# A four-layer graph network: the weight set-up ordered head by head, with one signal per head

## The diff under test

The loads of layer 1's weight and attention matrices alternate, head by head, and the two loads of a head raise one signal. TensorE transposes a head's weight and forms its first product, then goes on to the next head; each second product waits for the copy of its own head's first product. The copies follow that order. g1 is loaded, transposed and copied ahead of fc and g2. The cut diff:

```diff
-        wg_loaded, wa_loaded, wh_loaded, wf_loaded, w0_loaded, ws_loaded, wr_loaded = (
-            ctx.enter_context(nc.semaphore(f"w{n}_loaded")) for n in "gahf0sr")
+        wh_loaded, wf_loaded, w0_loaded, ws_loaded, wr_loaded = (
+            ctx.enter_context(nc.semaphore(f"w{n}_loaded")) for n in "hf0sr")
+        head_loaded = [ctx.enter_context(nc.semaphore(f"w_head{h}_loaded")) for h in range(HG)]
...
-        loads_f = whole((W.fc, "L1_gnn_fc_w"), (W.g2, "L1_gnn_g2_w"), (W.g1, "L1_gnn_g1_w"))
+        loads_f = whole((W.g1, "L1_gnn_g1_w"), (W.fc, "L1_gnn_fc_w"), (W.g2, "L1_gnn_g2_w"))
...
             pe.wait_ge(const_ready, 6)
-            pe.wait_ge(wg_loaded, 16 * len(loads_g))
+            r_done = []
             for h in range(HG):
+                pe.wait_ge(head_loaded[h], 32)
                 step(lambda b: pe_transpose_rows(pe, b, W.w[:, h, :, :], C.ident))
-            pe.wait_ge(wa_loaded, 16 * len(loads_a))
+                r_done.append(step(lambda b: mm_pairs(b, W.attn[:, h, :, :], lambda kc: W.w[:, h, kc, :])))
             for h in range(HG):
-                r_done = step(lambda b: mm_pairs(b, W.attn[:, h, :, :], lambda kc: W.w[:, h, kc, :]))
-            for h in range(HG):
-                step(lambda b: mm_pairs(b, W.w[:, h, :, :], lambda kc: W.r[:, h, kc, :]), needs=r_done)
+                step(lambda b: mm_pairs(b, W.w[:, h, :, :], lambda kc: W.r[:, h, kc, :]), needs=r_done[h])
...
             pe.wait_ge(wf_loaded, 16 * len(loads_f))
-            for src in (W.fc, W.g2, W.g1):
-                g1_done = step(lambda b: pe_transpose_rows(pe, b, src, C.ident))
+            g1_done = step(lambda b: pe_transpose_rows(pe, b, W.g1, C.ident))
+            for src in (W.fc, W.g2):
+                step(lambda b: pe_transpose_rows(pe, b, src, C.ident))
             step(lambda b: mm_pairs(b, W.fc, lambda kc: W.g1_t[:, kc, :]), needs=g1_done)
...
             for h in range(HG):
                 lower(G.w_t[h])
-            for h in range(HG):
                 copy(W.r[:, h, :, :])
...
+            copy(W.g1_t)
             lower(G.w_f)
             lower(G.w_g2)
-            copy(W.g1_t)
             lower(G.w_g)
...
             for h in range(HG):
-                high(h, G.w_t[h])
+                high(2 * h, G.w_t[h])
...
-            high(16, G.w_f)
-            high(17, G.w_g2)
+            high(17, G.w_f)
+            high(18, G.w_g2)
...
-            for dst, src in loads_g:
-                sp.dma_start(dst, src).then_inc(wg_loaded, 16)
-            for dst, src in loads_a:
-                sp.dma_start(dst, src).then_inc(wa_loaded, 16)
+            for h in range(HG):
+                for dst, src in (loads_g[h], loads_a[h]):
+                    sp.dma_start(dst, src).then_inc(head_loaded[h], 16)
```

## The computation

```python
def _L1_gnn_ref(h, adj, W, bW, attn, A_w, fc_w, g1_w, g2_w, gbias):
    Wh = jnp.einsum('bni,hoi->bhno', h, W) + bW[None, :, None, :]
    e = jnp.einsum('bhno,hop->bhnp', Wh, attn)
    scores = jnp.einsum('bhnp,bhmp->bhnm', e, Wh)
    A_mat = jnp.tanh(jnp.where(adj[:, None, :, :], scores, 0.0))
    hp = jax.nn.relu(jnp.einsum('bhnm,bhmo->bhno', A_mat, Wh))
    cat = jnp.transpose(hp, (0, 2, 1, 3)).reshape(hp.shape[0], hp.shape[2], -1)
    ha = cat @ A_w.T
    hf = h @ fc_w.T
    coeff = jax.nn.sigmoid(hf @ g1_w.T + ha @ g2_w.T + gbias)
    return hf * coeff + ha * (1.0 - coeff)

x = _layernorm(x + _L0_gnn_ref(x, adj, ...))
x = _layernorm(x + _L1_gnn_ref(x, adj, L1_gnn_W, L1_gnn_bW, L1_gnn_attn, ...))
x = _layernorm(x + _L2_gnn_ref(x, adj, ...))
x = _layernorm(x + _L3_gnn_ref(x, adj, ...))
```

## The kernel as it stood

| what | before |
|---|---|
| median of 3 runs | 2613.22 us (2611.3 to 2613.49) |
| the profiled execution | 2608.1 us, its span 2606.3 us |
| TensorE busy (PE) | 2537.0 us, 97% of the span |
| VectorE busy (DVE) | 1965.8 us, 75% |
| ScalarE busy (ACT) | 1389.6 us, 53% |
| GpSimd busy (POOL) | 918.4 us, 35% |
| mean granted TensorE clock | 0.989 |
| chain that ended last | PE 84%, DVE 7%, ACT 5% |

### One profiled run, no edit

How to read it: one execution, slowest core, us unless ns; L and a number is a source line. 1 busy time by engine, 2 the same in 40 slices (tenths; PEclk the granted TensorE clock), 3 DMA queues, 4 the chain that set the end, 5 groups by cost and what they waited for, 6 DMA issues and landing times.

```text
span 2606.3 us, 62634 instructions
## 1 busy us (share of the span) xinstructions
PE 2537.0 (97%) x21649; PEld 2259.9 (87%) x21649; DVE 1965.8 (75%) x6629; ACT 1389.6 (53%) x3893; POOL 918.4 (35%) x987
## 2 busy tenths in 40 slices
PE   8999999999999999999999999999999999999996
PEld 7888888898888898888898888898888898888885
DVE  3467777777777777777777777777777777877776
ACT  2355555645555655555655555655554555554653
POOL 2243333343333343323343323343323344323331
PEclk8999999999999999999999999999999999999998
DMA  5000000000000000000000000000000000000000
GB/s 147 5 9 17 14 16 2 15 15 15 13 15 2 15 15 15 15 13 2 15 15 15 15 13 2 15 15 15 15 13 2 15 15 15 15 13 3 16 6 9
DMA packets 61897, 40.37 MB, mean 15 GB/s; under 512 B 30480, under 2 KB 61456, under 8 KB 61840
## 3 DMA queue, kind: packets, MB, share of 16 engines
q1 hardware_dynamic: 61840, 39.62, 5.2%
HBM read 31.22 MB, written 8.39 MB: 15 GB/s over the span
## 4 chain that ended last, share of the span: by engine, by line
PE 84%; DVE 7%; ACT 5%; issue 2%; POOL 1%; DMA 0%; ACTq 0%; DVEq 0%; SPq 0%; POOLq 0%
PE bank L469 21%; PE bank L471 19%; PE bank L470 19%; PE bank L1438 4%; ACT arena L601 4%; PE bank L526 4%; PE bank L535 3%; PE bank L458 3%; PE bank L546 3%; PE bank L1428 3%; PE bank L1418 2%; PE bank L1449 2%; DVE b L1805 1%; DVE arena_r L637 1%; PE bank L958 1%
## 5 line engine op out<-in xcount | busy, mean ns | idle before, releaser
L400 POOL TENSOR_SCALAR l_ve<-l_mv 128x2 f32<-128x2 f32 x128 | 28.5, 223 | 1047.6 <-DVE l_mv L385 1045.4
L469 PE MATMUL bank<-arena_r 128*128 128x256 f32 x1024 | 308.3, 301 | 0.1
L471 PE MATMUL bank<-arena_r 128*128 128x256 f32 x1024 | 289.6, 283 | 0.0
L470 PE MATMUL bank<-arena_r 128*128 128x256 f32 x1024 | 289.1, 282 | 0.0
L1594 ACT ACTIVATE b<-b,s_sh 128x256 f32<-128x256 f32 x496 | 246.9, 502 | 36.4 <-DVE s_sh L642 36.4
L1869 POOL TENSOR_TENSOR arena_r<-a,arena_r 128x512 fp32r<-128x512 f32 x128 | 165.7, 1295 | 219.8 <-ACT arena_r L1530 217.6
L1864 POOL TENSOR_TENSOR arena_r<-a,arena_r 128x512 fp32r<-128x512 f32 x128 | 168.4, 1316 | 184.3 <-ACT arena_r L1536 181.9
L469 PEld LDWEIGHTS bank<-arena_r 128*128 128x128 f32 x1024 | 195.0, 190 | 39.9 <-issue 39.3
L1760 DVE SCALAR_TENSOR_TENSOR b<-bank,b 128x256 f32<-128x256 f32 x496 | 182.7, 419 | 36.6 <-ACT b L1594 24.7
L470 PEld LDWEIGHTS bank<-arena_r 128*128 128x128 f32 x1024 | 195.3, 191 | 0.0
L471 PEld LDWEIGHTS bank<-arena_r 128*128 128x128 f32 x1024 | 194.7, 190 | 0.0
(11 more groups left out here) (300 smaller groups left out, 9014.2 us busy)
## 6 DMA issues: line engine op xcount, KB each, us to landing
x_t_in<-in_x_t SPq DMA_DIRECT2D x32, 256.0 KB, 2.9
x_in<-in_x SPq DMA_DIRECT2D x32, 256.0 KB, 3.0
out<-x SPq DMA_DIRECT2D x32, 256.0 KB, 2.1
adj_a<-in_adj SPq DMA_DIRECT2D x32, 64.0 KB, 2.8
adj_t_in<-in_adj_t SPq DMA_DIRECT2D x32, 64.0 KB, 2.1
adj_b<-in_adj SPq DMA_DIRECT2D x32, 64.0 KB, 1.8
a<-in_L_gnn_W SPq DMA_DIRECT2D x4, 256.0 KB, 3.4
arena<-in_L_gnn_attn SPq DMA_DIRECT2D x4, 256.0 KB, 5.0
```

What stands on the lines that cost most here:

```text
L469: pe.matmul(out, w[0], x[0], start=first, stop=False)
L470: pe.matmul(out, w[0], x[1], start=False, stop=False)
L471: return pe.matmul(out, w[1], x[0], start=False, stop=last)
```

## Measured

New time over old: 0.997, so close to no change.

| | before | after |
|---|---|---|
| median of 7 executions each | 2612.46 us (2608.78 to 2614.64) | 2603.54 us (2602.6 to 2604.59) |
| the profiled execution | 2608.1 us, span 2606.3 us | 2603.54 us, span 2601.8 us |
| TensorE busy | 2537.0 us, 97% | 2537.7 us, 98% |
| mean granted clock of the profiled execution | 0.989 | 0.990 |

The ratio is 0.997 with a 95% interval of 0.996 to 0.998: 8.9 us less between the medians, but only 4.5 us between the spans of the two profiled executions.

What follows compares the result with a forecast made beforehand. TensorE was taken as the limiting engine. Waits of 2.5 + 0.75 + 1.2 = 4.45 us plus 1.2 us on average for the clock made some 5.7 us, for 2607.5 us, range 2603.5 to 2611.

Steps and rivals of the forecast that it cites:

- The direction: Whole kernel: faster by over 0.2% at chance 0.58, within 0.2% at 0.38, slower at 0.04.
- the three waits: Holes in TensorE's set-up chain: first loads 2.5 us, hand-over to second products 0.75, ahead of fc and g1 1.2; sum 4.45.
- the term for the clock: Product of fc and g1: with the clock at its upper level 1.8 us less, two chances in three, 1.2 us on average.
- The wait for the first loads: Start of TensorE: only the first weight and first attention matrix needed, start at 4.5 us, 2.5 us earlier than 7.04.
- gaps between the heads: First products: later heads' loads should be in before TensorE reaches them; the losing case had the early start bring gaps.
- The hand-over between first and second products: Second products: they need only the first head's copy, long done, not the copy at 17.52 us; 0.75 us saved.
- The copy of g1 ahead of two others: Ahead of the product of fc and g1: VectorE copies g1 two copies of 0.6 us earlier, 1.2 us saved.
- a way to lose: Set-up: early start brings gaps between heads, clock of 0.5 falls on denser products behind column products; over 7 us, giving 2616 us.

## Review

### Why the prediction was right, and where it was too small

The forecast was 2607.5 us (2603.5 to 2611), 5.7 us less than the 2613.22 us then known of the kernel before; measured were 2603.54 us, 8.9 us less than the 2612.46 us beside it, and 7.1 us less in a second measurement. The direction and the three waits held. The time lies inside the range by only 0.04 us (2604.11 us in the second measurement), so that it fell inside at all was partly luck: the term for the clock was too small. The milestones of the set-up, means of five traces of the kernel before and two of the changed kernel, show where the time came from:

| milestone, us | before | after | won so far | forecast |
|---|---|---|---|---|
| TensorE's first transpose | 7.15 | 4.27 | 2.9 | 2.5 |
| end of the second products | 26.01 | 22.17 | 3.8 | 3.25 |
| product of fc and g1 starts | 31.59 | 26.56 | 5.0 | 4.45 |
| first step of `w_map` | 39.42 | 32.50 | 6.9 | 5.65 |
| first store | 231.11 | 223.68 | 7.4 | 5.65 |
| span | 2608.84 | 2602.00 | 6.8 | 5.65 |

**The main cause, shown.** TensorE bounds the set-up as it bounds the loop, and the change took waits off it ahead of the loop: 5.0 us until the product of fc and g1 starts. From the first store on both kernels take the same, 2377.0 to 2379.1 us in every trace, so what is won in the set-up arrives at the end. With the start alone delayed, so that TensorE's first step waited for the first four loads again, the changed kernel took 2606.92 us against 2604.11 us on the same chip: the early start alone is worth 2.8 us. The other 4.3 us to the kernel before beside it (2611.21 us) are about what the two other waits (1.0 and 1.2 us) and the clock (1.9 to 2.4 us) come to.

**The wait for the first loads: forecast 2.5 us, measured 2.9.** TensorE now waits for two loads in place of four. The second load lands 2.9 us after its issue, less than the 3.4 us assumed. The forecast also feared gaps between the heads; none came, each head's two loads were in before TensorE reached it. TensorE begins slowly wherever it begins: in the changed kernel's two traces the first head's product took 3.41 and 3.08 us and the later ones 1.73. The transposes and first products together took 10.5 to 11.5 us in the five traces before and 10.7 and 11.3 us after, so on average nothing of the early start went back. The Trainium skill's "TensorE: Matmul & The Clock Gate", section "What's actually happening", says of the count of slow matmuls at a kernel's start that "it's run-variable", by how the start falls against the clock gate's own timing. The spread of these durations from trace to trace agrees with that.

**The hand-over between first and second products: forecast 0.75 us, measured 1.0.** The second products no longer wait for the last copy, and the wait is gone from the chain. Behind the wait they took 7.19 us, without it 6.92, and that 0.3 us is the difference.

**The copy of g1 ahead of two others: forecast 1.2 us, measured 1.2.** TensorE's idle time ahead of the product of fc and g1, the hole, went from 2.54 to 1.34 us. With the g1 part of the change alone the kernel took 2607.75 us against 2610.03 us beside it; with the head-by-head order alone 2604.59 us. The two differences, 2.3 and 5.4 us, add up to 7.7 us, near the whole, but each is known only to about 2 us.

**The clock: the term that was mis-sized.** The forecast took 1.2 us on average, as 1.8 us at two chances in three, for the product of fc and g1 alone, and read its state from one trace of the kernel before. At the upper level the product takes 1.99 us, not the 1.8 us that half of 3.55 gives. Measured were 1.9 us between the product's start and `w_map`, and 0.5 us more until the first store. The runs showed three things in its place:

- The clock behind the hole differs from execution to execution: in five traces of before, with the hole of 2.54 us in each, the product took 3.55, 1.99, 2.96, 3.25 and 3.58 us. With the hole shortened or filled it took 1.99 us in all five traces, and with the head-by-head order alone, where the hole was still 2.54 us, 1.99 us in the one trace.
- The lower clock can reach past the product, or come only behind it. In the execution of 2614.25 us the columns behind it (32 products of one column each) took 6.63 us in place of 3.48. With g1 alone moved they took 3.86 us and with the filled hole 4.39 us, though the product ahead of them took 1.99 us.
- TensorE's idle time in the hole makes low-clock executions frequent. When 20 spare transposes filled the hole of the kernel before, with the product not started earlier, the median fell by 1.5 us, and executions at a mean granted clock of 0.988 or less went from 17 of 35 to none of 11. With the old order of the heads such executions were 36 of 67 with the wide hole and none of 22 with the hole short or filled; with the head-by-head order 4 of 12 with the wide hole and 2 of 29 with the short one.

The hole is not all of it. From the start of the product of fc and g1 to the first product of the next weights (map with q), behind `w_map`, all four traces with the head-by-head order took 11.8 to 12.0 us, the one with the wide hole among them. The seven with the old order took 12.1 us once and 13.3 to 16.6 us otherwise, 13.3 us with the short hole and 13.4 us with the filled one. So part of what the clock gave seems to go with the new order of the heads; how the order would do it, no run shows.

The forecast also named a way to lose: an early start that puts the lower level on the dense products behind the columns, for over 7 us. Behind the columns the granted clock was indeed 0.56 over `w_map` in the changed kernel, but it was 0.50 there in the kernel before, so nothing was lost by it.

**The base.** The forecast read its differences from one trace and took them off a median. That execution took 2608.1 us, the fastest seen until then and 4.4 us under the median of 2612.46 us, so its trace cannot show the time at lower clock that executions at the median have. That is why the two spans differ by 4.5 us and the medians by 8.9; the second measurement's 7.1 us and the mean traces' 6.8 us are the better size.

**What stays open.** In the execution of 2611.78 us the clock is 0.51 from 55 to 69 us, behind and between later column products, with TensorE busy all the time. So idle time is not all that goes ahead of a lower clock, and what else it takes was not tested. That a filled or shorter hole makes low-clock executions rarer is seen in their counts; the one trace with the filled hole had lower clock too, only later. The five traces of before differ by 4.1 us between the product's start and `w_map`, so the 1.9 to 2.4 us put down to the clock are a rough size.

### What to carry to other kernels

In a set-up that runs once, find the first instruction of the bounding engine and every hole in its chain, and let each step wait for exactly the load and the copy it reads; here 5 us came from three such waits, and they arrived at the end. Take the width of a hole on TensorE as only part of its price: here the work behind it ran at the lower clock in some executions. Before differences of a few microseconds are read off two traces, look at the spread of executions and their mean clock, since one trace shows only one of several courses that the set-up takes.

### What the runs showed of the hardware

- Behind 2.54 us without matrix work the same product took 2.96 to 3.58 us in four traces of the kernel before (granted clock 0.55 and 0.65 in two of them) and 1.99 us in the fifth and in the one with only the heads reordered; behind 1.34 us it took 1.99 us in both traces of the changed kernel.
- With spare transposes in the hole the product took 1.99 us at a granted clock of 1.00, but the columns right behind it ran at 0.76 in the same trace.
- The granted clock was 0.51 for 13.7 us (55.3 to 69.0 us of the execution of 2611.78 us) with TensorE busy throughout, in a stretch with many products of one column.
- A mean granted clock lower by 0.003 goes with about 6 us of this kernel's time: the executions of before at 0.987 took 2613.6 to 2615.3 us and those at 0.990 2607.4 to 2610.0 us.
- The first matmuls of the program run at half speed (a product of 3.41 us, later 1.73) while the granted clock's column says 1.00 for that stretch; the durations are to be believed there.
- A load of 256 KB, fourth in the queue, took 4.34 to 5.25 us from issue to landing in the traces of the kernels that wait for it, which alone moves TensorE's start by up to 0.9 us.
